# Issuing ScalarE's first four x loads ahead of its two sigmoids

## The chip, the cores and the metric

The kernel runs on the 8 cores of one Trainium2 chip, one batch element on each, with no exchange between cores. The metric is the device time of the slowest core in microseconds. Each core has five engines with their own instruction queues (TensorE, VectorE, ScalarE, GpSimd, and SP, which only issues transfers) and 16 DMA engines that serve the transfers of all queues.

## The reference, cut to what matters

```python
# x: (8, 2048, 1024); core b takes x[b]. All weights 1024 x 1024.
xg = gelu(x)                                  # tanh form
for each direction (fwd, bwd):
    xb = xg @ Wx + bx
    gate_x = sigmoid(xb @ Wgx + bgx);  gate_a = sigmoid(xb @ Wga + bga)
    a = gate_a * sigmoid(a_logit)             # a_logit: 1024 values
    xin = sqrt(1 - a*a) * (gate_x * xb)
    h = linear_scan(a, xin)                   # along the 2048 positions
    y_dir = h @ Wo + bo
y = (y_fwd + y_bwd)/2 + x
r = x + (gelu(y) @ ld_W + ld_b + x)
x1 = layernorm(r)
f = clip((x1 @ sign(weights).T) * scale + bias, -100, 100)
out = layernorm(x1 + f)
```

## The kernel before

Each core holds its x transposed: 1024 features as 8 chunks of 128 partitions, 2048 positions along the free axis. Weights are stored as 8 slabs, one for each output chunk o; a slab is 128 partitions by 1024 values, 512 KB in HBM as f32 and 256 KB in SBUF, because GpSimd's transfers cast to bf16 on the way.

A small builder writes one instruction list for each engine in program order. `bd.op(engine, ...)` appends an instruction with its semaphore waits, worked out from the buffers that it reads and writes. An engine executes its list in order, so where a line stands in the source sets what it is queued behind on its own engine, and nothing else. A transfer's issue is an instruction of the engine that issues it. Each kind of transfer (dW for GpSimd's weights, dX for SP's, dO for ScalarE's) cycles over 8 semaphores, and an issue waits until the transfer that used its semaphore before has landed (L101 to L105); so GpSimd's ninth weight slab waits for its first.

The start of the kernel is the part that the change touches.

- L251: SP loads `vecs` (52 KB: the biases and the two a_logit vectors).
- L253 and L257: ScalarE computes sigmoid(a_logit) for both directions, waiting for vecs. L261 to L283: small VectorE operations and memsets, the first ones waiting for vecs and for the sigmoids, since they write the same small tile.
- L287: GpSimd loads the eight Wxf slabs. `_wxb` (L294) issues the eight Wxb slabs behind them.
- L311, `p1_dma(i)`: loads half chunk i of x (i = 0 to 15; chunk i // 2, half i % 2; 128 x 1024 f32, 512 KB) into slot i % 8. Even i are issued by SP, odd i by ScalarE. L322 issues the first eight.
- L324 to L335: for each i, ScalarE computes Gelu of half chunk i into bf16 (L329), and then half chunk i + 8 is issued into the freed slot, by SP or ScalarE again. The even ones thus wait on SP for ScalarE's Gelu.

Below, x0 to x15 are these half chunks.

Then `p2_direction` runs for both directions: for each output chunk o, 32 matmuls of 128x512 (8 input chunks times 4 column blocks) and one eviction by ScalarE that adds a bias. The first group (o = 0) needs all 16 half chunks and so can end only behind the last Gelu; every later group has its inputs by then, and TensorE runs dense through this stage and the gates (`gates_direction`, with its scans on VectorE). After the gates come the output projections with their Wof and Wob slabs in a ring of eight (L481), the layer with ld_W, the layer norms and the last matrix, in two halves of the positions.

Of the kernel before, what the change touches and what calls it, by code (L numbers as in the profile page):

```python
# [7 lines left out]
AF = mybir.ActivationFunctionType  # L8
# [14 lines left out]
VCOL = {n: i * 8 for i, n in enumerate(VEC_NAMES)}  # L23
# [148 lines left out]
def build_program():  # L172
# [16 lines left out]
    vecs_sb = nc.alloc_sbuf_tensor("vecs_sb", [128, 8 * len(VEC_NAMES)], F32)  # L189
    dvec_sb = nc.alloc_sbuf_tensor("dvec_sb", [128, 48], F32)  # L190
    ones_sb = nc.alloc_sbuf_tensor("ones_sb", [128, 1], BF16)
    onesf_sb = nc.alloc_sbuf_tensor("onesf_sb", [1, 128], F32)
    onesb_sb = nc.alloc_sbuf_tensor("onesb_sb", [1, 128], BF16)
# [16 lines left out]
    bd = Builder(nc)  # L210
# [23 lines left out]
    vecsB = Buf("vecs")  # L234
    dvecB = Buf("dvec")
    onesB = Buf("ones")
# [10 lines left out]
    def ae_col(d, o):  # L247
# [2 lines left out]

    bd.op("sync", lambda e: e.dma_start(vecs_sb[:], vecs_hbm.ap()),  # L251
          writes=[vecsB], inc="dX", step=16)
    bd.op("scalar", lambda e: e.activation(dvec_sb[:, 0:8],  # L253
                                           vecs_sb[:, VCOL["af"]:VCOL["af"] + 8],
                                           AF.Sigmoid),
          reads=[vecsB], writes=[dvecB], inc="sc")
    bd.op("scalar", lambda e: e.activation(dvec_sb[:, 8:16],  # L257
                                           vecs_sb[:, VCOL["ab"]:VCOL["ab"] + 8],
                                           AF.Sigmoid),
          reads=[vecsB], writes=[dvecB], inc="sc")  # L260
    bd.op("vector", lambda e: e.tensor_add(dvec_sb[:, 16:24],  # L261
                                           vecs_sb[:, VCOL["bof"]:VCOL["bof"] + 8],
                                           vecs_sb[:, VCOL["bob"]:VCOL["bob"] + 8]),
          reads=[vecsB], writes=[dvecB], inc="dv")
    bd.op("vector", lambda e: e.tensor_scalar_mul(dvec_sb[:, 16:24],
                                                  dvec_sb[:, 16:24], 0.5),
          reads=[dvecB], writes=[dvecB], inc="dv")
    bd.op("vector", lambda e: e.tensor_scalar_mul(dvec_sb[:, 24:32],
                                                  vecs_sb[:, VCOL["fsc"]:VCOL["fsc"] + 8],
                                                  2.0),  # L270
          reads=[vecsB], writes=[dvecB], inc="dv")
    bd.op("vector", lambda e: e.tensor_scalar_add(dvec_sb[:, 32:40],
                                                  vecs_sb[:, VCOL["fbi"]:VCOL["fbi"] + 8],
                                                  100.0),
          reads=[vecsB], writes=[dvecB], inc="dv")
    bd.op("vector", lambda e: e.memset(dvec_sb[:, 40:41], 200.0),
          writes=[dvecB], inc="dv")
    bd.op("vector", lambda e: e.memset(ones_sb[:], 1.0), writes=[onesB], inc="dv")
    bd.op("vector", lambda e: e.memset(onesf_sb[:], 1.0), writes=[onesB], inc="dv")
    bd.op("vector", lambda e: e.memset(onesb_sb[:], 1.0), writes=[onesB], inc="dv")  # L280
    eps_ap = srows.ap()[0:1, 4096:4097]
    epsB = Buf("eps")
    bd.op("vector", lambda e: e.memset(eps_ap, EPS), writes=[epsB], inc="dv")  # L283
# [3 lines left out]
    for oc in range(CH):  # L287
# [4 lines left out]
              writes=[WxfS[oc]], inc="dW", step=16)  # L292
# [18 lines left out]
    def p1_dma(i):  # L311
        c, hh = i // 2, i % 2
        sl = i % 8
        eng, q = (("sync", "dX") if i % 2 == 0 else ("scalar", "dO"))
        bd.op(eng,
              lambda e, c=c, hh=hh, sl=sl:
              e.dma_start(xcP1_ap[sl],
                          x_hbm.ap()[c * 128:(c + 1) * 128,
                                     hh * 1024:(hh + 1) * 1024]),
              writes=[xcP1[sl]], inc=q, step=16)  # L320

    for i in range(8):  # L322
        p1_dma(i)
    for i in range(2 * CH):  # L324
        c, hh = i // 2, i % 2
        sl = i % 8
        bd.op("scalar",
              lambda e, c=c, hh=hh, sl=sl:
              e.activation(A1.ap()[:, c * 2048 + hh * 1024: c * 2048 + (hh + 1) * 1024],  # L329
                           xcP1_ap[sl], AF.Gelu_apprx_tanh),  # L330
              reads=[xcP1[sl]], writes=[xgH[c][hh]], inc="sc")
        if i + 8 < 2 * CH:
            p1_dma(i + 8)
        if i == 7 and wxb_load:
            wxb_load.pop(0)()  # L335
# [189 lines left out]
    for h in range(2):  # L525
        for q in range(2):
# [20 lines left out]
            for o in os_:  # L547
# [9 lines left out]
                for k in range(CH):  # L557
                    for t in range(2):
# [11 lines left out]
                      reads=[PS[slot], xc56[sl]], writes=[uB[sl % 2]], inc="dv")  # L570
# [5 lines left out]
                      reads=[uB[sl % 2], dvecB], writes=[g2[o * 2 + h]], inc="sc")  # L576
# [170 lines left out]
    for h in range(2):  # L747
# [8 lines left out]
        for o in range(CH):  # L756
# [16 lines left out]
            if h == 0 and sgn_q:  # L773
# [6 lines left out]
                  reads=[xc6[xsl]], writes=[uB[sl]], inc="sc")  # L780
# [5 lines left out]
                  reads=[PS[slot], uB[sl], vecsB], writes=[r1B[o]], inc="dv")  # L786
            if h == 0:
# [4 lines left out]
                      reads=[r1B[o]], writes=[rsqB[sl]], inc="sc")  # L792
# [47 lines left out]
    for h in range(2):  # L840
# [7 lines left out]
        for o in range(CH):  # L848
# [13 lines left out]
            if not bg and deferred:  # L862
                deferred.pop(0)()
                if o == CH - 1:
# [6 lines left out]
                  reads=[PS[slot], dvecB], writes=[uB[sl]], inc="sc")  # L871
# [4 lines left out]
                  reads=[uB[sl], dvecB], writes=[uB[sl]], inc="sc")  # L876
# [7 lines left out]
                  reads=[uB[sl], x1B[o]], writes=[r2B[o]] + war, inc="dv")  # L884
# [3 lines left out]
                  reads=[r2B[o]], writes=[r2bfB[o]], inc="dv")  # L888
# [117 lines left out]
```

How the kernel before makes its waits and increments, by code:

```python
        def thunk(e, wl=tuple(wl), emits=tuple(emits), tok=tok, step=step):  # L118
            for s, v in wl:
                e.wait_ge(sems[s], v)
            inst = None
            for em in emits:
                inst = em(e)
            if tok is not None:
                inst.then_inc(sems[tok[0]], step)
# [18 lines left out]
        def thunk(e, head=tuple(head), per=tuple(per), tiles=tuple(tiles),  # L144
                  tok=tok):
            for s, v in head:
                e.wait_ge(sems[s], v)
            inst = None
            for (lh, rh, oa, st, sp), wl in zip(tiles, per):
                for s, v in wl:
                    e.wait_ge(sems[s], v)
                inst = e.matmul(oa, lh, rh, start=st, stop=sp)
            inst.then_inc(sems[tok[0]], 1)
# [758 lines left out]
    def final_wait(e):  # L912
        for base in ("dO", "dX"):
            for j in range(Builder.DMA_POOL):
                nm = f"{base}{j}"
                if bd.counts.get(nm, 0):
                    e.wait_ge(bd.sems[nm], bd.counts[nm])
```

## Time and profile before

| | us |
|---|---|
| median of 3 runs (769.29, 769.69, 772.63) | 769.69 |
| the profiled execution | 767.42 |
| its span on the slowest core (core 3) | 765.9 |
| spans of the eight cores | 742.4 to 765.9 |
| TensorE busy, core 3 | 630.0 (82%) |
| ScalarE busy, core 3 | 354.2 (46%) |
| VectorE busy, core 3 | 330.6 (43%) |

The span is the time from the first to the last instruction on a core. All rows are of core 3 unless a group says another. In the page's strip of 40 slices each digit is the busy share of a slice of 19.1 us in tenths. "SPq" and "ACTq" mark instructions that issue transfers on SP and ScalarE; the time beside them is that of the issue and not of the transfer. A chain of waits is the work that ended last, followed back from the end, at each step to what released it.

### The profile page before, as it was taken

What the parts mean: (1) busy time and instruction counts of PE and PEld (TensorE: products, weight loads), DVE (VectorE), ACT (ScalarE), POOL (GpSimd) and SP (SyncE); (2) the same over time, 40 slices, a digit from 0 to 9 for tenths busy, and PEclk for the clock granted to TensorE, in tenths of its full rate; (3) what the DMA queues carried; (4) which work ended last, traced back from release to release, by engine and by line L of the source; (5) the groups of instructions that cost most, each with busy time, mean ns of one, the idle gap of its engine ahead of it and who ended that gap; (6) DMA issues with size and microseconds to landing.
All of it is one profiled execution on the core that took longest, in us unless ns stands there. A gap on an engine that the chain in (4) does not pass through costs nothing.

```text
span 765.9 us, 7244 instructions; the slowest of 8 cores (742.4 to 765.9 us)
## 1 busy us (share of the span) xinstructions
PE 630.0 (82%) x2720; PEld 264.3 (35%) x2720; DVE 330.6 (43%) x193; ACT 354.2 (46%) x262; POOL 48.7 (6%) x92
## 2 busy tenths in 40 slices
PE   0337999999999999999999979998995798775510
PEld 0003444444444444444444434443331243221100
DVE  0000000001776876768763211124469389475263
ACT  2333223334768778687761211124472567534710
POOL 2011000000000000000132111000000000000000
PEclk9999999999999999999999989998998989887855
DMA  8999000002222223222449996446630000012024
GB/s 160 196 211 147 2 1 1 0 1 28 42 42 34 37 42 42 39 31 40 69 65 200 219 222 111 117 134 196 221 110 1 0 1 1 37 73 111 0 73 146
DMA packets 23218, 61.34 MB, mean 80 GB/s; under 512 B 2704, under 2 KB 2704, under 8 KB 23184
## 3 DMA queue, kind: packets, MB, share of 16 engines
q0 software_dynamic: 12672, 23.07, 20.7%
q1 hardware_dynamic: 8208, 29.42, 12.6%
q10 hardware_dynamic: 2304, 8.39, 3.9%
q8 instruction: 22, 0.36, 0.2%
q14 instruction: 12, 0.10, 0.0%
HBM read 75.55 MB, written 8.39 MB: 110 GB/s over the span
## 4 chain that ended last, share of the span: by engine, by line
PE 65%; DMA 16%; DVE 9%; ACT 6%; issue 3%; ACTq 1%; DVEq 0%; SPq 0%; POOLq 0%
PE psA L152 35%; PE psB L152 30%; DMA A<-x 7%; DMA A<-Wof 4%; DVE A L719 2%; DMA out<-A 2%; DMA A<-Wob 2%; DVE A L712 2%; DVE A L783 1%; ACT A L868 1%; DVE A L683 1%; DMA A<-Wffn 1%; DVE srows L611 1%; DVE A L690 1%; ACT srows L614 1%
## 5 line engine op out<-in xcount | busy, mean ns | idle before, releaser
L152 PE MATMUL psA<-A 128*128 128x512 bf16 x1536 | 367.0, 397 | 73.4 <-ACT A L329 33.7
L152 PEld LDWEIGHTS psA<-A 128*128 128x128 bf16 x1536 | 151.7, 101 | 283.3 <-issue 121.5
L152 PE MATMUL psB<-A 128*128 128x512 bf16 x1024 | 228.6, 382 | 0.8 <-DVE A L568 0.8
L152 PEld LDWEIGHTS psB<-A 128*128 128x128 bf16 x1024 | 100.6, 98 | 124.1 <-issue 5.3
L429 DVE TENSOR_SCALAR A<-A,dvec_sb 128x2048 f32<-128x2048 f32 x16 | 20.6, 1286 | 183.4 <-ACT A L425 183.4
L440 DVE TENSOR_TENSOR A<-A 128x2048 f32<-128x2048 f32 x16 | 36.7, 2292 | 51.0 <-ACT A L433 51.0
L573 ACT ACTIVATE A<-A,dvec_sb 128x1024 bf16<-128x1024 f32 x16 | 18.4, 1149 | 76.2 <-DVE A L568 76.2
L425 ACT ACTIVATE A<-psB,vecs_sb 128x2048 f32<-128x2048 f32 x16 | 31.5, 1968 | 32.0 <-PE psB L152 32.0
L152 PE MATMUL psB<-A,ones_sb 128*1 128x512 bf16 x128 | 33.8, 394 | 14.0 <-ACT A L894 11.3
L431 ACT ACTIVATE A<-A 128x2048 f32<-128x2048 f32 x16 | 30.6, 1911 | 23.8 <-DVE A L429 23.8
L568 DVE SCALAR_TENSOR_TENSOR A<-psA,A 128x1024 f32<-128x1024 f32 x8 | 9.8, 1225 | 66.1 <-PE psA L152 53.8
L438 DVE TENSOR_TENSOR A<-A 128x2048 f32<-128x2048 f32 x16 | 36.6, 2284 | 0.0
L452 DVE TENSOR_TENSOR_SCAN A<-A 128x2048 bf16<-128x2048 f32 x8 | 35.4, 4425 | 0.9 <-DVE A L440 0.2
L446 DVE TENSOR_TENSOR_SCAN A<-A 128x2048 bf16<-128x2048 f32 x8 | 35.4, 4425 | 0.8
L356 ACT ACTIVATE A<-psB,vecs_sb 128x2048 bf16<-128x2048 f32 x8 | 15.7, 1968 | 41.7 <-PE psB L152 41.7
L329 ACT ACTIVATE A<-A 128x1024 bf16<-128x1024 f32 x16 | 16.6, 1054 | 34.7 <-DMA A<-x 32.7
L868 ACT ACTIVATE A<-psA,dvec_sb 128x1024 f32<-128x1024 f32 x16 | 19.2, 1199 | 28.9 <-DVE A L719 18.2
L356 ACT ACTIVATE A<-psA,vecs_sb 128x2048 bf16<-128x2048 f32 x8 | 15.7, 1968 | 35.8 <-PE psA L152 35.8
L421 ACT ACTIVATE A<-psA,vecs_sb 128x2048 f32<-128x2048 f32 x16 | 31.5, 1969 | 0.2
L433 ACT ACTIVATE A<-A 128x2048 f32<-128x2048 f32 x16 | 30.6, 1911 | 0.2
L783 DVE SCALAR_TENSOR_TENSOR A<-psA,vecs_sb,A 128x1024 bf16<-128x1024 f32 x16 | 20.4, 1280 | 21.1 <-ACT A L778 12.6
L880 DVE SCALAR_TENSOR_TENSOR A<-A 128x1024 f32<-128x1024 f32 x16 | 19.6, 1222 | 20.7 <-ACT A L874 20.7
(54 smaller groups left out, 341.5 us busy)
## 6 DMA issues: line engine op xcount, KB each, us to landing
A<-x SPq DMA_DIRECT2D x40, 512.0 KB, 6.9
A<-x ACTq DMA_DIRECT2D x8, 512.0 KB, 24.0
A<-Wof POOLq DMA_DIRECT2D x16, 256.0 KB, 9.0
A<-Wob POOLq DMA_DIRECT2D x16, 256.0 KB, 11.5
A<-Wffn SPq DMA_DIRECT2D x8, 512.0 KB, 5.6
out<-A ACTq DMA_DIRECT2D x8, 512.0 KB, 4.1
out<-A SPq DMA_DIRECT2D x8, 512.0 KB, 3.9
A<-Wxf POOLq DMA_DIRECT2D x8, 256.0 KB, 30.7
```

Source lines behind the costliest of these rows:

```text
L152: inst = e.matmul(oa, lh, rh, start=st, stop=sp)
L356: e.activation(xb_arena.ap()[:, o * 2048:(o + 1) * 2048], pst.ap()[:], AF.Identity, bias=vcol(bias_name, o)),
L421: e.activation(gx_ap[p], psA.ap()[:], AF.Sigmoid, bias=vcol(bgx_name, o)),
L425: e.activation(ga_ap[p], psB.ap()[:], AF.Sigmoid, bias=vcol(bga_name, o)),
L431: bd.op("scalar", lambda e, p=p: e.activation(tb_ap[p], ab_ap[p], AF.Square), reads=[abB[p]], writes=[tbB[p]], inc="sc")
L433: bd.op("scalar", lambda e, p=p: e.activation(tb_ap[p], tb_ap[p], AF.Sqrt, bias=1.0, scale=-1.0), reads=[tbB[p]], writes=[tbB[p]], inc="sc")
L438: e.tensor_mul(gx_ap[p], gx_ap[p], xb_arena.ap()[:, o * 2048:(o + 1) * 2048]),
L440: bd.op("vector", lambda e, p=p: e.tensor_mul(gx_ap[p], gx_ap[p], tb_ap[p]), reads=[gxB[p], tbB[p]], writes=[gxB[p]], inc="dv")
L446: e.tensor_tensor_scan(hview, ab_ap[p], gx_ap[p], 0.0, ALU.mult, ALU.add),
L452: e.tensor_tensor_scan(hview[:, ::-1], ab_ap[p][:, ::-1], gx_ap[p][:, ::-1], 0.0, ALU.mult, ALU.add),
L783: e.scalar_tensor_tensor(r1view[:, o * 1024:(o + 1) * 1024], ps_ap(slot, 0, 1024), vcol("ldb", o), u_ap[sl], ALU.add, ALU.add),
L868: e.activation(u_ap[sl], ps_ap(slot, 0, 1024), AF.Relu, bias=dvec_sb[:, 32 + o:33 + o], scale=dvec_sb[:, 24 + o:25 + o]),
```

## The change

The block that clears `eps`, declares the weight and x buffers, lets GpSimd issue the eight Wxf slabs, defines `p1_dma` and issues the first eight x loads moves from behind the vecs-dependent sigmoids and small VectorE operations to right behind the issue of vecs. No instruction is added, removed or changed. On ScalarE the four issues of x1, x3, x5 and x7 now stand ahead of the two sigmoids. On VectorE one memset stands ahead of the first operation that waits. SP's and GpSimd's own orders stay what they were.

```diff
     bd.op("sync", lambda e: e.dma_start(vecs_sb[:], vecs_hbm.ap()),
           writes=[vecsB], inc="dX", step=16)
+    eps_ap = srows.ap()[0:1, 4096:4097]
+    epsB = Buf("eps")
+    bd.op("vector", lambda e: e.memset(eps_ap, EPS), writes=[epsB], inc="dv")
+
+    WxfS = rA4lo.new("Wxf", CH)
+    WxbS = rA4hi.new("Wxb", CH)
+    for oc in range(CH):
+        bd.op("gpsimd", ... dma_start(A4 slab oc <- w_hbm["Wxf"] slab oc) ...)
+
+    def _wxb(): ...
+    wxb_load = [_wxb]
+
+    xgH = ...; xcP1 = ...; xcP1_ap = ...
+
+    def p1_dma(i):
+        c, hh = i // 2, i % 2
+        sl = i % 8
+        eng, q = (("sync", "dX") if i % 2 == 0 else ("scalar", "dO"))
+        bd.op(eng, ... dma_start(xcP1_ap[sl], x chunk c, half hh) ...)
+
+    for i in range(8):
+        p1_dma(i)
     bd.op("scalar", lambda e: e.activation(dvec_sb[:, 0:8],
                                            vecs_sb[:, VCOL["af"]:VCOL["af"] + 8],
                                            AF.Sigmoid),
...
     bd.op("vector", lambda e: e.memset(onesb_sb[:], 1.0), writes=[onesB], inc="dv")
-    eps_ap = srows.ap()[0:1, 4096:4097]
...
-    for i in range(8):
-        p1_dma(i)
     for i in range(2 * CH):
         c, hh = i // 2, i % 2
         sl = i % 8
```

## Rows read from the trace of the kernel before

**Rows 1.** The page, busy tenths in 40 slices, core 3.
```profile
PE   0337999999999999999999979998995798775510
...
DMA  8999000002222223222449996446630000012024
```

**Rows 2.** Chain of waits from 0 to 120 us: start us, us, what.
```profile
1.07 2.47 DMA vecs_sb<-vecs
...
3.61 1.28 ACT L253
...
9.21 30.26 DMA A<-x
...
40.69 21.29 DMA A<-x
...
64.27 9.10 PE psB L152 x32
```

**Rows 3.** TensorE's waits from 64 to 460 us: total, times, longest, in us.
```profile
PE psA L152 <- DMA A<-Wof: 4.5, 1, 4.5
```

**Rows 4.** Timeline of SP and ScalarE to 20 us: start us, us, instruction.
```profile
2.91 2.70 SPq L317 DMA_DIRECT2D A<-x  x1
5.22 5.24 ACTq L317 DMA_DIRECT2D A<-x  x4
11.84 1.06 ACT L329 ACTIVATE A<-A 128x1024 bf16<-128x1024 f32 x1
12.97 0.33 SPq L317 DMA_DIRECT2D A<-x  x1
19.43 1.06 ACT L329 ACTIVATE A<-A 128x1024 bf16<-128x1024 f32 x1 [6.54 <-DMA A<-x]
```

**Rows 5.** DMA queues (packets, MB, share) in 2:7, 5:7, 2:10, 10:54, 52:54, 54:62.
```profile
q1 hardware_dynamic: 249, 0.48, 67.7%
...
q1 hardware_dynamic: 82, 0.33, 95.3%
...
q1 hardware_dynamic: 334, 0.77, 57.1%
...
q10 hardware_dynamic: 1007, 3.70, 34.7%
q0 software_dynamic: 1049, 1.92, 34.1%
q1 hardware_dynamic: 960, 3.48, 31.1%
...
q1 hardware_dynamic: 21, 0.06, 8.6%
...
q0 software_dynamic: 532, 0.97, 85.9%
q10 hardware_dynamic: 145, 0.50, 20.3%
```

**Rows 6.** GpSimd's timeline, the issue of its tenth slab: start us, us, instruction.
```profile
19.24 0.53 POOL L298 DMA_DIRECT2D A<-Wxb  x1 [3.85 <-DMA A<-Wxf]
```

**Rows 7.** The cores: span and mean granted clock.
```profile
core 1: 764.8 us, clock 0.936
```

**Rows 8.** Core 0: queue q10 in 51:56, and TensorE's longest wait in 380:560.
```profile
q10 hardware_dynamic: 152, 0.52, 27.8%
...
PE psA L152 <- DVE A L783: 6.5, 4, 3.8
```

**Rows 9.** Core 3, chain from 400 to 470 us, and TensorE's busy time and clock 452:462.
```profile
423.53 28.32 DMA A<-Wof
451.98 9.88 PE psA L152 x32
461.86 6.91 PE psB L152 x32
...
452.00:462.00 10.00, 10.00 (x34) 3.93 (x35) 0.00 (x0) 0.00 (x0) 0.53 (x1) 0.71 1.04 234
```

More of the change, by code:

```diff
@@ L252, in build_program @@
           writes=[vecsB], inc="dX", step=16)
[L253 to L280, printed above, removed]
     eps_ap = srows.ap()[0:1, 4096:4097]
@@ L323, in build_program @@
         p1_dma(i)
+    bd.op("scalar", lambda e: e.activation(dvec_sb[:, 0:8],
+                                           vecs_sb[:, VCOL["af"]:VCOL["af"] + 8],
+                                           AF.Sigmoid),
+          reads=[vecsB], writes=[dvecB], inc="sc")
+    bd.op("scalar", lambda e: e.activation(dvec_sb[:, 8:16],
+                                           vecs_sb[:, VCOL["ab"]:VCOL["ab"] + 8],
+                                           AF.Sigmoid),
+          reads=[vecsB], writes=[dvecB], inc="sc")
+    bd.op("vector", lambda e: e.tensor_add(dvec_sb[:, 16:24],
+                                           vecs_sb[:, VCOL["bof"]:VCOL["bof"] + 8],
+                                           vecs_sb[:, VCOL["bob"]:VCOL["bob"] + 8]),
+          reads=[vecsB], writes=[dvecB], inc="dv")
+    bd.op("vector", lambda e: e.tensor_scalar_mul(dvec_sb[:, 16:24],
+                                                  dvec_sb[:, 16:24], 0.5),
+          reads=[dvecB], writes=[dvecB], inc="dv")
+    bd.op("vector", lambda e: e.tensor_scalar_mul(dvec_sb[:, 24:32],
+                                                  vecs_sb[:, VCOL["fsc"]:VCOL["fsc"] + 8],
+                                                  2.0),
+          reads=[vecsB], writes=[dvecB], inc="dv")
+    bd.op("vector", lambda e: e.tensor_scalar_add(dvec_sb[:, 32:40],
+                                                  vecs_sb[:, VCOL["fbi"]:VCOL["fbi"] + 8],
+                                                  100.0),
+          reads=[vecsB], writes=[dvecB], inc="dv")
+    bd.op("vector", lambda e: e.memset(dvec_sb[:, 40:41], 200.0),
+          writes=[dvecB], inc="dv")
+    bd.op("vector", lambda e: e.memset(ones_sb[:], 1.0), writes=[onesB], inc="dv")
+    bd.op("vector", lambda e: e.memset(onesf_sb[:], 1.0), writes=[onesB], inc="dv")
+    bd.op("vector", lambda e: e.memset(onesb_sb[:], 1.0), writes=[onesB], inc="dv")
     for i in range(2 * CH):
```

## The prediction

> **What bounds the kernel now.** I read the page first. TensorE is at nine tenths or more from the fifth of the 40 slices on, but in the first three (57 us) at 0, 3 and 3 tenths while the DMA engines stand at 8 and 9 [rows 1]: the start is a transfer stage. The chain of waits says which transfers end it [rows 2]: vecs lands, ScalarE loads a table (1.28 us) and runs the sigmoids, issues x loads, the last of them at 9.21 us; that one (x7) takes 30.26 us to land; its Gelu releases x15's load into the same slot, issued at 40.69, 21.29 us to landing; then Gelu, one matmul pair, and from 64.27 us dense matmuls. After that TensorE's list of waits has nothing over 1 us up to 460 us but one wait of 4.5 us for a Wof slab [rows 3]. So what ends x15's landing earlier goes through to the end nearly whole.
>
> The timelines of the two issuing engines [rows 4] show the order that the diff changes. SP issues vecs at 1.07 [rows 2] and then x0, x2, x4 and x6, until 5.6 us (the fourth held 2.70 us). ScalarE's four issues (x1, x3, x5, x7) start only at 5.22, behind the second sigmoid, and take 5.24 us, until 10.46. Then the Gelu table, Gelu 0 at 11.84, and SP's x8 at 12.97.
>
> The queues by stretch [rows 5]: q1 is SP's, q10 ScalarE's, q0 GpSimd's weights. From 2 to 10 us q10 has no row: 4.8 us after ScalarE's first issue nothing of it has moved, because SP's backlog is ahead. From 10 to 54 us all three queues are busy for nearly equal shares (34.7, 34.1 and 31.1%). From 54 us q1 is empty, q10 still has 0.50 MB of x to move, and q0 takes 85.9% of the engines.
>
> **The change, part by part.** Nothing is removed or added; ScalarE's four x issues go ahead of the two sigmoids, and one VectorE memset ahead of VectorE's wait for them. SP's and GpSimd's own order stays: SP still has vecs first, GpSimd its eight Wxf slabs.
>
> Step 1, the issues: x1's moves from 5.22 to about 1.1 us, when SP's first runs. It no longer stands behind SP's four loads, so I expect q10's first packets near 2.5 instead of past 10 us.
>
> Step 2, the head of the transfer stage. With two x queues I let 2 to 7 us move no more x than one queue did (0.48 MB less 0.05 of vecs: 0.43), since a lone q1 already held the engines for 95.3% from 5 to 7 [rows 5]. From 7 to 10 q0 is active; one x queue of two moved 0.77 - 0.48 = 0.29 MB. As two of three they move at the rate of 10 to 54 us: (3.48 + 3.70) / 44 = 0.163 MB/us, 0.49 MB. At 10 us x has then moved 0.92 MB instead of 0.77 - 0.05 = 0.72: 0.20 MB ahead, 0.20 / 0.163 = 1.2 us.
>
> Step 3, the tail. Both x queues now begin together and carry eight loads each (4.19 MB), so they should end together, and the stretch in which one x queue faces q0 alone goes. It holds 0.50 MB and lasts from 54 to the landing at 61.98, 8.0 us; at 0.163 MB/us it is 3.1 us: 4.9 us saved. Some straggling stays: q1's own last 0.06 MB took the 2 us from 52 to 54 [rows 5], where its half of the rate needs 0.7, so I take 1.3 us off. Bounds of this step: nothing saved if the two still end 7 us apart, and the full 4.9.
>
> Step 4, what is delayed. ScalarE's sigmoids now wait for its own four issues. These end between 1.1 + 5.24 = 6.3 and, if they are held by the backlog just as long, 10.5 us. After them come table (1.28), two sigmoids (0.5), table (1.28): Gelu 0 starts between 9.5 and 13.6 us against 11.84. The late end costs nothing: x8 waits for Gelu 0 and would be issued at 14.7 instead of 12.97, but q1 then still has x2, x4 and x6 queued, 1.57 MB, 19 us at its 0.08 MB/us. Gelu 1, which waits for x1 until 19.43 us now, should come soon behind Gelu 0, and that frees later slots earlier. Without that cover it would be 1.8 us once. What else waits for the sigmoids: VectorE's small operations and L429, in the gates stage, which TensorE reaches only after the 15 dense groups that begin at 64.27. VectorE's moved memset hides there too; vecs itself is read by the first eviction, behind the whole stage. If vecs lands later because q10 competes with it, that falls in step 4's range.
>
> Step 5, weights. x moving sooner means weights moving later. Wxf slab 1 landed at 19.24 (GpSimd's reissue shows it [rows 6]) and is needed at 64.27; 45 us of cover. The total is the same, and the Wxb slabs are wanted only eight groups later, of 6.91 us each at full clock [rows 9]. Cost nothing.
>
> Sum on core 3: 1.2 + 4.9 - 1.3 = 4.8 us; its own execution 767.42 (span 765.9) becomes 762.6. The median of the three runs is 769.69, 2.3 above that execution, so the forecast is 769.69 - 4.8, about 764.9.
>
> Does it hold for the slowest core? Core 3 has the longest span, 765.9 us; the next, core 1, 764.8 [rows 7]. On the fast core 0 one x queue alone moves 0.52 MB from 51 to 56 us [rows 8]; at 0.163 MB/us that is 3.2 of the 5 us. With the same head and straggling it gains 1.2 + 1.8 - 1.3 = 1.7. So 2 to 5 us by core; the late cores have the longer tails and gain more, and one of them sets the time.
>
> The Trainium skill (DMA: Bandwidth & Descriptors, Queues, rings and completion order) says that each DMA engine takes turns between the queue rows that have work. The near-equal shares of 10 to 54 us agree with it, and by it the sum above stands. The same page (Issuing engines are not separate DMA queues) says that issuing from several engines saves only the issue time, since all share the same engines. Its view is the first rival: by it the time would be about 768.5.
>
> **The rivals.**
> Rival A, hidden transfers: the engines are full anyway, and the order changes little. For: DMA at 0.95 from 5 us on [rows 5], and 9 MB in 10 to 54 us alone. Against: those megabytes include the weights, which are not wanted yet, and their share is what the tail gives away. If q10 stays held behind q1 as before, just 4 us sooner, about half the head is won and no tail: 0.6 to 2 us, 768.5.
>
> Rival B, more gained. From 5 to 7 us one queue moved 166 GB/s at 95.3% [rows 5], while all three later move (3.70 + 1.92 + 3.48) / 44 = 207 with the same engines; q1 reads only the first halves of x's rows, q10 the second. If two x queues move 207 from 3 to 7 us as well, another 0.35 MB is ahead, 2.1 us, and with no straggle (1.3) the gain is 8.2: 761.5.
>
> Rival C, slower. At about 424 us the output-projection stage is transfer-bound. On core 3 a Wof slab issued at 423.53 lands 28.32 us later, TensorE waits 4.5 us, its clock falls to a mean of 0.71 over the next 10 us and the first group takes 9.88 instead of 6.91 us: 7.5 us in all [rows 9]. Core 0, early, waits for no slab there; its longest is for VectorE [rows 8]. If the late cores catch up with the early ones by 3 us, they ask memory for these slabs at the same time. Were the wait of the slowest core to double, with its clock, it gives back 7.5 us: 769.7 - 4.8 + 7.5 = 772.4, slower. It decides from 4.8 us of added wait and half-clock on. Against: each core's slab loads are released by its own TensorE, so most of the pattern shifts as one.
>
> **How the numbers follow.** Forecast case (gain of 3 to 7 us, 762.7 to 766.7) 0.58; rival A 0.22; rival B 0.10; rival C 0.10. 0.5% is 3.8 us, about what can be told from no change. Faster by more: three quarters of the first case plus all of B, 0.54. Slower by more needs rival C beyond 12 us of loss, or something unseen: 0.08. Within: 0.38. The forecast is near the bound, so I lean little. For 8 in 10 I take 760.5 (B's full size) to 770.5 (C at its decision point and the spread of the three runs); the likeliest case's own range is 762.7 to 766.7.
>
> **What would show it.** Step 1: q10 packets in the stretch 2 to 5 us, ScalarE's issues from about 1.1 us. Step 2: at least 0.85 MB of x by 10 us. Step 3: q1's and q10's last packets within 2 us of each other, x15 landed near 57, dense matmuls from 59.5 us on instead of 64.27. Step 4: Gelu 0 between 9.5 and 13.6 us, Gelu 1 right behind. Step 5: no TensorE wait for Wxf or Wxb. The forecast is wrong if the dense start moves under 2 us, or if it moves 5 and the wait for Wof (4.5 us on core 3) grows by as much.

## The result and the profile after

| | before | after |
|---|---|---|
| median of 10 runs, us | 769.11 (764.32 to 777.38) | 759.47 (755.46 to 762.19) |
| ratio, 95% interval | | 0.9881 (0.9851 to 0.9911) |
| the profiled execution, us | 767.42 | 761.14 |
| its slowest core, span | core 3, 765.9 | core 7, 759.6 |

The change gains 1.2%, about 9.6 us. The forecast was 764.9 in a range of 760.5 to 770.5: the sign is right, the size about double, and the time is outside the range by 1 us.

The chain of waits of the changed kernel, core 7, 0 to 80 us (start us, us, what), to set beside [rows 2]:

```profile
3.74 24.96 DMA A<-x
...
28.79 1.06 ACT A L329
...
29.92 20.19 DMA A<-x
...
53.35 8.05 PE psB L152 x32
```

The last x is now x14 on SP's queue, landed at 50.11 instead of x15 at 61.98, 11.9 us earlier. The dense stage starts at 53.35 instead of 64.27, 10.9 us earlier. The timeline to 20 us, for [rows 4]:

```profile
1.06 2.66 ACTq L289 DMA_DIRECT2D A<-x  x4
1.06 0.37 SPq L251 DMA_DIRECT2D vecs_sb<-vecs  x1
5.03 1.28 ACT L296 ACT_TABLE_LOAD   x1 [5.03 <-DMA vecs_sb<-vecs]
12.27 2.00 ACT L329 ACTIVATE A<-A 128x1024 bf16<-128x1024 f32 x2
```

ScalarE's four issues take 2.66 us and not 5.24; Gelu 0 and 1 run back to back at 12.27. SP's x0, issued at 1.49 us as before, now has its first packet at 5.38 us instead of 3.33: with ScalarE's queue ahead, it is SP's that starts late. The DMA queues of core 7 in 2:5, 5:7, 2:10, 10:44 and 44:50 us (packets, MB, share), for [rows 5]. As there, q1 is SP's queue, q10 ScalarE's and q0 the weights':

```profile
q10 hardware_dynamic: 77, 0.32, 55.9%
q1 hardware_dynamic: 144, 0.05, 23.0%
...
q10 hardware_dynamic: 87, 0.29, 61.9%
q1 hardware_dynamic: 53, 0.22, 26.4%
...
q10 hardware_dynamic: 255, 0.98, 49.9%
q1 hardware_dynamic: 287, 0.60, 27.5%
q0 software_dynamic: 55, 0.11, 12.1%
...
q0 software_dynamic: 912, 1.67, 37.5%
q10 hardware_dynamic: 886, 3.20, 32.0%
q1 hardware_dynamic: 910, 3.31, 31.8%
...
q1 hardware_dynamic: 99, 0.34, 30.0%
q10 hardware_dynamic: 11, 0.02, 0.9%
```

From these the 11.9 us split as follows, all against the x rate of before, 0.163 MB/us (0.05 MB of vecs is taken off):
- Head: by 10 us 0.98 + 0.60 - 0.05 = 1.53 MB of x have moved, against 0.72: 0.81 MB, 5.0 us.
- Middle: 3.20 + 3.31 = 6.51 MB in 34 us is 0.191 MB/us; at 0.163 it would have taken 39.9: 5.9 us.
- Tail: the last 0.36 MB take 6.1 us, 3.9 more than at that rate; before it was 4.9 more: 1.0 us.

But the span shrank by only 6.3 us. TensorE's waits of core 7 from 56 to 460 us, then the chain and TensorE's busy time and clock behind the wait, for [rows 3, 9]:

```profile
PE psA L152 <- DMA A<-Wof: 11.6, 1, 11.6
```
```profile
417.70 30.27 DMA A<-Wof
448.11 8.72 PE psA L152 x32
```
```profile
448.00:458.00 10.00, 9.89 (x39) 4.16 (x40) 0.00 (x0) 0.00 (x0) 1.06 (x2) 0.83 1.01 167
```

The wait for a Wof slab grew from 4.5 to 11.6 us on the slowest core. The clock loss behind it was no larger than before: the granted clock is 0.83 over these 10 us against 0.71, and the first group takes 8.72 us against 9.88. So 10.9 us of earlier start, less 7.1 of longer wait, plus 1.2 here and 1.0 on the first dense group (8.05 us against 9.10) make 6.0 of the 6.3.

### The profile page after: what moved, and what is told of

Its sections match the earlier page's. It is cut to its first block, busy times and chain, and to the rows that moved or that the text cites. A ratio compares the mean times of both kernels' runs of the same rounds, so it can differ in the third digit from the quotient of the medians.

```text
span 759.6 us, 7244 instructions; the slowest of 8 cores (733.4 to 759.6 us)
## 1 busy us (share of the span) xinstructions
PE 626.2 (82%) x2720; PEld 263.4 (35%) x2720; DVE 330.5 (44%) x193; ACT 353.6 (47%) x262; POOL 48.7 (6%) x92
## 4 chain that ended last, share of the span: by engine, by line
PE 62%; DMA 17%; DVE 9%; ACT 6%; issue 4%; SPq 0%; ACTq 0%; DVEq 0%; POOLq 0%
PE psA L152 32%; PE psB L152 30%; DMA A<-x 6%; DMA A<-Wof 4%; DMA A<-Wob 3%; DVE A L719 2%; DMA A<-Wffn 2%; DMA out<-A 2%; DVE A L783 2%; DVE A L712 2%; ACT A L868 1%; DVE A L683 1%; ACT A L778 1%; DVE srows L611 1%; DVE A L690 1%
## 5 line engine op out<-in xcount | busy, mean ns | idle before, releaser
L356 ACT ACTIVATE A<-psB,vecs_sb 128x2048 bf16<-128x2048 f32 x8 | 15.7, 1967 | 40.7 <-PE psB L152 40.7
L356 ACT ACTIVATE A<-psA,vecs_sb 128x2048 bf16<-128x2048 f32 x8 | 15.7, 1967 | 35.8 <-PE psA L152 35.8
L783 DVE SCALAR_TENSOR_TENSOR A<-psA,vecs_sb,A 128x1024 bf16<-128x1024 f32 x16 | 20.4, 1280 | 19.6 <-ACT A L778 12.8
```

What stands on the lines that cost most here:

```text
L356: e.activation(xb_arena.ap()[:, o * 2048:(o + 1) * 2048], pst.ap()[:], AF.Identity, bias=vcol(bias_name, o)),
L783: e.scalar_tensor_tensor(r1view[:, o * 1024:(o + 1) * 1024], ps_ap(slot, 0, 1024), vcol("ldb", o), u_ap[sl], ALU.add, ALU.add),
```

## The experiments

"First eviction" is the start of ScalarE's first L356, just behind the first matmul group: 64.37 us on core 3 before, 53.45 on core 7 after. Every core's times count from its own first instruction. Of two neighbouring cores (0 and 1, 2 and 3, and so on) one is mostly some us behind the other; below it is the late one.

### What the issue order does

**e1**: only x1 and x3 ahead of the sigmoids.

```diff
-    for i in range(8):
+    for i in (0, 1, 2, 3, 4, 6):
         p1_dma(i)
     ... (the two sigmoids)
+    for i in (5, 7):
+        p1_dma(i)
```


> The changed kernel, but only x1 and x3 are issued ahead of the sigmoids; x5 and x7 follow behind them. Theory 1 (what counts is that q10 has work from 2 us on, two loads are enough until the rest is issued near 7 us): first eviction of the slowest core near 53.5 us as in the changed kernel (53.45), x moved by 10 us about 1.5 MB. Rival (each of the four issues counts, as it keeps q10 deep): half of the gain, first eviction near 58 to 59 us.

One execution, 760.12 us; first evictions 49.1 to 52.5 us, 1.54 MB of x by 10 us on core 2. The whole gain is there with two of the four issues, as far as one execution tells. Theory 1 holds in this: what counts is that the second queue has work early, not how deep it is.

**e2** and **e10**: the kernel before, with SP's x4 and x6 (e2), or x2, x4 and x6 (e10), held until x0 has landed. **e11**: the kernel before with all Wxf loads held until Gelu 0.

```diff
     for i in range(8):
-        p1_dma(i)
+        p1_dma(i, after=[xcP1[0]] if i in (4, 6) else ())   # e2; e10: (2, 4, 6)
# e11
-    for oc in range(CH):
-        bd.op("gpsimd", ... Wxf slab oc ...)
...
+        if i == 0:
+            wxf_load(range(CH), after=[xgH[c][hh]])
```


> The kernel before, but SP issues x4 and x6 only once x0 has landed; ScalarE's four issues stay behind the sigmoids (5.2 us). Theory 1 (q10 stood still until 10 us because SP's four loads had filled the path that both share): q10's first packets come near 6.5 us instead of 10.5 and ScalarE's four issues take under 3 us instead of 5.2; first eviction between 56 and 61 us. Rival (q10's late start is due to ScalarE's own issue time and to memory): q10 still starts near 10 us, first eviction at 64 us or, with SP's loads delayed, later.

> The kernel before, but SP issues x2, x4 and x6 only once x0 has landed (one load of x on SP's queue when ScalarE issues its four at 5 us). With two loads on SP's queue, q10 still started at 9.8 us. Theory A (one SP load that waits for room ahead of it is enough to hold q10, and it was x2): q10's first packets come by 7 us. Theory B (something else holds q10 until about 10 us, such as GpSimd's weight issues of 1.5 to 5.9 us): q10 still starts at 9 to 10 us.

> The kernel before, but all of GpSimd's Wxf loads wait for Gelu 0 (about 11 us). Theory B (GpSimd's loads hold q10): ScalarE's four issues take under 3 us and q10's first packets come near 6 us. Theory A (SP's loads hold q10): q10 starts at 9 to 10 us as before, with x moved by 10 us higher only because q1 has the engines for itself, 1.0 MB or more.

The queues from 2 to 9 us, of e2, of e10 and of e11 (each its slowest core):

```profile
q1 hardware_dynamic: 302, 0.64, 58.5%
q0 software_dynamic: 76, 0.16, 16.6%
```
```profile
q1 hardware_dynamic: 287, 0.58, 60.7%
q0 software_dynamic: 148, 0.29, 32.4%
```
```profile
q1 hardware_dynamic: 319, 0.72, 79.6%
```

None has a q10 row, though ScalarE's first issue stood near 5 us in all three. q10's first packets came at 9.7 to 10.3 us (e2), 8.9 to 10.3 (e10) and 10.1 to 11.4 (e11). So neither the depth of SP's backlog, as I had written, nor the weights are needed to hold q10: with one load of SP's and the weights it starts late, and with SP's four loads and no weights too. That either of them is enough by itself is not excluded, since no run took away both. What all runs share is that an issue into engines that are already moving data sees its first packet 3.8 to 6.3 us later, and in the changed kernel, where ScalarE issues at 1.06 us, 1.1 to 2.0 us later. Why is open.

e2 ran at 765.5 us with first evictions at 54.4 to 58.6: holding SP back lets the two queues end within 3 us of each other. On its slowest core, core 2, the last x lands at 54.01, 8.0 us before 61.98. The head gives nothing (0.73 MB by 10 us), and 6.04 MB move from 10 to 44 us where core 3 before moved 5.50, worth 3.3 us; about 4.6 us are left for the tail. So e2 gains in the tail, but not there alone. e10 overdid it: 770.63 us, q1 ends last at 53.9 to 60.1. e11 ran at 766.76 us with first evictions at 53.3 to 58.4.

### Where the rate of x comes from

**e3**: both halves of a chunk on one queue, even chunks on SP, odd ones on ScalarE. **e5**: the same in the kernel before. **e4**: ScalarE's second halves four chunks away from SP's first halves. **e16**: Wxf slabs in the order 1, 0, 3, 2, ...

```diff
# e3, e5
-        eng, q = (("sync", "dX") if i % 2 == 0 else ("scalar", "dO"))
+        eng, q = (("sync", "dX") if c % 2 == 0 else ("scalar", "dO"))
# e4, in p1_dma and in the Gelu loop
-        c, hh = i // 2, i % 2
+        c, hh = (i // 2 + 4 * (i % 2)) % 8, i % 2
# e16, the Wxf loop
-    for oc in range(CH):
+    for oc in (1, 0, 3, 2, 5, 4, 7, 6):
```


> The changed kernel, but SP loads both halves of the even chunks and ScalarE both halves of the odd ones; order of slots and Gelus unchanged. Both queues read first halves at the same time, of different rows. Theory 2 (the middle stretch is faster than before, 0.191 against 0.163 MB/us of x, because the two halves of the same rows are read close together): x's rate from 10 to 44 us falls back to 0.16 to 0.17, first eviction of the slowest core at 57 us or later, and from 5 to 7 us the two queues move well under 256 GB/s. Rival (the rate comes from two balanced queues, whatever they read): rate 0.19, first eviction 53 to 54 us.

> The changed kernel, but ScalarE's queue loads the second halves of chunks 4, 5, 6, 7, 0, 1, 2, 3 while SP's loads the first halves of chunks 0 to 7 (and the Gelus follow that order). The queues read different halves, four chunks apart. The first matmul group then waits longer for its middle chunks and has more left at the end, up to 8 us, so it is judged by the landing of the last x, 50.1 us in the changed kernel. Theory 2 (same rows, close in time): x's rate from 10 to 44 us is 0.16 to 0.17, last x at 55 us or later. Rival (different halves are enough, the rows don't matter): 0.19 and 50 us.

> The kernel before, but SP loads both halves of the even chunks and ScalarE both of the odd ones. In the changed kernel this cost 3 to 5 us of x landing (49.6 to 55 on the slow cores), because both queues read the same half of different rows at a time. Theory (what makes x fast is two queues on different halves at once): here q1 alone at the start is as slow as before (166 GB/s from 5 to 7 us), and the middle rate is at most the 0.170 MB/us of before. Rival (by-chunk order is slow for another reason in the changed kernel only): rate 0.18 or more.

> The changed kernel with the Wxf slabs issued in the order 1, 0, 3, 2, 5, 4, 7, 6: the same bytes, but the weights read other columns at each time. Theory W (which columns the weights read beside x sets the rate of the middle): the rate from 10 to 40 us moves by 5% or more from 0.187 (slow cores) to either side. Rival H: it stays within 3%, last x at 49 to 50.5 us.

| one execution each | us | x by 10 us, MB | x rate, 10 to 44 us, MB/us | last x packet, latest core, us |
|---|---|---|---|---|
| after (core 7) | 761.14 | 1.53 | 0.191 | 50.0 |
| e4 (core 7) | 764.37 | 1.55 | 0.190 | 50.1 |
| e16 (core 5) | 761.85 | 1.55 | 0.187 | 50.4 |
| e3 (core 1) | 757.87 | 1.20 | 0.169 | 55.2 |
| e5 (core 2) | 769.5 | 0.92 | 0.201 | 52.0 |

e4 says that the rows don't matter: my theory 2 falls, its rival is right. e16 says that the weights' columns don't. In e3 the first x of each queue are the same half of different rows, and the head is smaller; the rate of the middle is too. But e5, the same assignment in the order of before, has the fastest middle of all. So the middle is not a simple matter of which queue reads which half. Nor did a queue run dry: on core 3 before and on core 7 after, no two packets that follow each other on q1 or on q10 start more than 0.4 us apart from 10 to 44 us.

The times do not follow the landing of x. e3 ran at 757.87 us, as fast as the changed kernel, though its late cores start their dense stage at 58.4 to 59.9 us and not at 52.8 to 53.8: its longest Wof waits are 4.2 to 6.3 us and not 5.8 to 11.6. e5, on the other side, has its last x packet at 52.0 us, where the kernel before has it at 62.8, and gains nothing. The Wof wait has a section of its own below. e4's first group waits for its middle chunks as expected (first evictions to 59.6 us), so it is judged by the landing alone.

**e13**, **e14** and **e15** hold all weights until Gelu 13: the changed kernel, the same by chunk, and the kernel before.

```diff
-    for oc in range(CH):
-        bd.op("gpsimd", ... Wxf slab oc ...)
...
-        if i == 7 and wxb_load:
-            wxb_load.pop(0)()
+        if i == 13:
+            wxf_load(range(CH), after=[xgH[c][hh]])
+            wxb_load.pop(0)()
```


> The changed kernel with all weight loads held until Gelu 13: x alone, SP reads first halves, ScalarE second halves. Theory H (two queues on different halves of the rows use the memory better): x moves at 0.25 MB/us or more from 5 us on, last x near 34 to 37 us. Rival W (the rates differ because of what the weights read beside them): the rate is as in e14, whatever it is.

> As e13, but SP loads both halves of the even chunks and ScalarE both of the odd ones, so that both queues read the same half at a time. Theory H: 0.17 to 0.20 MB/us, last x at 43 us or later. Rival W: the same rate as e13, within 5%.

> The kernel before (ScalarE's issues behind the sigmoids) with all weight loads held until Gelu 13. Theory H: q1 alone moves 0.166 MB/us until q10 starts near 10 us, then both together as in e13 (0.25), so that the last x is about 4 us behind e13's. Rival (the order of before is slow throughout): the rate after 10 us stays 10% under e13's.

The queues from 5 to 10 us, x alone, of e13, e14 and e15 (slowest cores 7, 5 and 7):

```profile
DMA packets 434, 1.58 MB, mean 315 GB/s; under 512 B 49, under 2 KB 49, under 8 KB 434
q10 hardware_dynamic: 241, 0.86, 63.0%
q1 hardware_dynamic: 193, 0.72, 36.9%
```
```profile
DMA packets 276, 1.02 MB, mean 203 GB/s; under 512 B 28, under 2 KB 28, under 8 KB 276
...
q10 hardware_dynamic: 161, 0.59, 53.5%
q1 hardware_dynamic: 115, 0.42, 33.7%
```
```profile
DMA packets 241, 0.91 MB, mean 181 GB/s; under 512 B 20, under 2 KB 20, under 8 KB 241
q1 hardware_dynamic: 241, 0.91, 93.8%
```

The engines are busy for 99.9, 87.2 and 93.8% of these 5 us, and yet they move 315, 203 and 181 GB/s. So the busy share does not tell the rate, and two x queues moved more than one. Theory H is not settled by this. In e14, core 5, q1 has its first x packet only at 6.8 us, so that 203 is in part the rate of one queue. On core 1 both queues are at work by 5 us. From 5 to 7 us, at first both on first halves, they are slow; from 9 to 10 us, when each has moved about one load (0.52 MB) or more and so both are mostly on second halves, they are fast. And one queue alone is not bound to 181: here e14, core 1, in 5:7 and in 9:10, then e15, core 7, in 9:10:

```profile
DMA packets 69, 0.24 MB, mean 119 GB/s; under 512 B 11, under 2 KB 11, under 8 KB 69
```
```profile
DMA packets 118, 0.41 MB, mean 406 GB/s; under 512 B 19, under 2 KB 19, under 8 KB 118
```
```profile
DMA packets 72, 0.28 MB, mean 279 GB/s; under 512 B 4, under 2 KB 4, under 8 KB 72
...
q1 hardware_dynamic: 72, 0.28, 86.7%
```

What is shown is that the assignment changes the head: by 10 us x had moved 1.16 to 1.71 MB on the cores of e14 and 1.81 to 2.13 on those of e13. From 10 us on they differ little (269 against 291 GB/s from 10 to 20 us), and their last x packets land at 34.2 and 35.5 us: theory H's price for the whole stage (43 us or later) was wrong. e15 ends at 39.0, 4.8 us behind e13, as forecast. They ran at 748.97, 754.39 and 758.0 us, which is not the price of x alone: in e13, core 7, TensorE waits 41.5 us for the first Wxf slab, held behind x.

The rate also swings within one kernel, with no edit. Core 3 before, 10 to 44 us in 40 slices of 0.85 us, busy tenths and rate:

```profile
DMA  9998999999898998999999999899997999999799
GB/s 96 137 186 137 308 323 349 347 275 183 159 190 164 198 195 205 270 318 294 222 154 190 147 181 164 157 161 171 157 140 173 166 258 345 313 188 147 111 123 140
```

At a busy share of 0.7 to 0.9 and more it lies between 96 and 349 GB/s. What sets these swings is open; with eight cores loading at once, the others' transfers are a candidate that no run tested.

### What the weights take, and the Wof wait

**e6**: only Wxf slab 0 early, slabs 1 to 7 and Wxb behind Gelu 9. **e7** and **e8**: the slabs of ld_W (Wld) loaded in the second half (h = 1) of the output projection instead of the first, in the changed kernel and in the one before. **e9**: e6 and e7 together. **e12**: e9 with e1's order.

```diff
# e6, e9, e12
+    wxf_load([0])
...
+        if i == 9:
+            wxf_load(range(1, CH), after=[xgH[c][hh]])
+            wxb_load.pop(0)()
# e7, e8, e9, e12
-                wld_slab_load()
+                if h == 1:
+                    wld_slab_load()
```


> The changed kernel, but GpSimd issues only Wxf slab 0 at the start; slabs 1 to 7 and then Wxb wait for Gelu 9. If the weights' third of the transfer engines is what x still pays for, x moves at the 0.256 MB/us that two queues reached alone from 5 to 7 us until Gelu 9, and its last half lands near 38 to 42 us instead of 50.1; first eviction of the slowest core 41 to 45 us, no new wait for Wxf slab 1 beyond 3 us, time 759.5 - 8 to 12 = 748 to 752. Rival: memory and not the queues' turns limits x (rate stays 0.19), last x at 47 to 50 us and the weights then come late: 757 to 762.

> The changed kernel, but the eight Wld slabs are loaded in the second half (h = 1) of the output projection instead of the first. Theory (TensorE's wait for Wof, 4.5 us before and 11.6 after on the slowest core, comes from too many transfers between 388 and 450 us, and gives back what the start gained): the wait falls under 1 us on all cores, time near 750 (759.5 less 11.6 and some 2 to 3 of half clock on the slowest core, but the other cores had 6 to 7 us of it: 749 to 752). Rival (the wait comes from a single late slab or from the x reloads, not from the amount): the wait stays over 4 us, time 757 or more.

> The kernel before, with the Wld slabs moved in the same way. If the wait for Wof (4.5 us plus 3 of half clock) is taken away here too, 769.3 becomes about 762, and the distance to e7_wld_late is the whole 10.9 us by which the change brings the dense stage forward (762 against 751). Rival: the distance is 9 to 10 us as between the two kernels without this edit, so the wait gave nothing back.

> The changed kernel with both edits: x ahead of the weights, and the Wld slabs in h = 1. The gains add, since one is at the start and the other at 390 to 450 us: 759.5 - 10 - 9 = 740, between 737 and 744. Rival: the earlier start is given back elsewhere (a wait for Wxb or Wgxf, whose loads come later): 748 to 750.

> Kernel e9 (x ahead of the weights, Wld late) with only x1 and x3 issued ahead of the sigmoids, as in e1, whose x rate was 0.199 instead of 0.187 MB/us on the slow cores. If that rate is due to the order, the first eviction comes 1 to 2 us before e9's 42.8 and the time is 735; if it was one execution's luck, 736.6 again.

| | median us | ratio to before, 95% | first eviction, latest core | longest Wof wait |
|---|---|---|---|---|
| e6 | 742.86 | 0.969 (0.961 to 0.977) | 43.04 | 5.6 |
| e7 | 748.09 | 0.973 (0.965 to 0.982) | 53.49 | none |
| e8 | 758.43 | 0.988 (0.984 to 0.991) | 65.33 | none |
| e9 | 736.59 | 0.958 (0.950 to 0.967) | 42.84 | none |
| e12 | 736.41 | 0.957 (0.950 to 0.964) | 41.86 | none |

Each ratio is to runs of the kernel before that were made beside it (median 767.58 us, for e12 771.85).

e6, core 1, chain (start us, us, what) and queues from 10 to 34 us:

```profile
24.99 14.15 DMA A<-x
...
42.38 8.51 PE psB L152 x32
```
```profile
q1 hardware_dynamic: 975, 3.53, 49.1%
q10 hardware_dynamic: 874, 3.16, 42.8%
q0 software_dynamic: 106, 0.18, 6.2%
```

Without the weights beside it x moves at (3.53 + 3.16) / 24 = 0.279 MB/us, and the time falls by more than forecast (742.9 against 748 to 752). The weights' share was a real cost of the stage. The first eviction of the latest core comes at 43.04 us instead of 53.81, 10.8 us earlier; most of the rest of the 16.6 us goes with the Wof wait, whose longest is 5.6 us in this execution and 11.6 in that of the changed kernel. Where that wait is absent (e7 to e9), the same edit is worth 11.5 us (748.09 to 736.59). In e7, core 2, and e9, core 5, TensorE's list of waits up to 505 us holds one line each; no Wof is in it:

```profile
PE psA L152 <- DVE A L784: 4.5, 1, 4.5
```
```profile
PE psA L152 <- DVE A L788: 4.3, 1, 4.3
```

None of the eight cores has a Wof wait in e7, e8, e9 or e12. So the Wof wait comes from the amount of transfers in its stage, as the theory had it. Taking it away gains 11.4 us after (759.47 to 748.09) and 10.7 before (769.11 to 758.43). The change is worth 10.3 us without the wait and 9.6 with it: by the medians 0.7 us was given back, against the 7.1 us by which the wait differs between the two profiled executions. The bound is loose: e7 has four runs from 744.5 to 756.3 us, and the interval of its ratio alone is 6.4 us wide to either side. e9 is the best kernel: 736.6 us; e12's 736.4 is the same.

The wait varies from execution to execution, and goes with how close neighbouring cores are (first evictions, then Wof waits, us):

| | cores 0, 1 | 2, 3 | 4, 5 | 6, 7 |
|---|---|---|---|---|
| before | 58.7, 63.9: 0, 4.7 | 58.0, 64.4: 3.3, 4.5 | 58.9, 64.1: 0, 3.7 | 65.7, 62.1: 4.8, 0 |
| after | 51.9, 53.8: 0, 6.9 | 53.0, 51.6: 7.3, 3.6 | 50.1, 52.8: 0, 5.8 | 51.6, 53.5: 0, 11.6 |
| e5 | 51.7, 54.9: 0, 8.3 | 52.8, 53.7: 10.3, 12.3 | 54.6, 51.8: 13.3, 0.6 | 53.2, 52.3: 12.0, 2.8 |

In each pair the later core waits longer, and with 1 to 3 us between them longer than with 4 to 6. The pattern holds over all 14 profiled executions that load the Wld slabs in the first half, 56 pairs: where the two first evictions are at most 3.2 us apart, the longer of the two waits is 5.1 to 14.1 us; where they are 4.2 us or more apart, 0 to 5.1. The changed order also brings the cores of a pair closer, from 3.5 to 6.4 us apart to 1.4 to 2.7, and that goes with the growth of its waits. In e5 nothing of an earlier start is left: its dense stage starts 9 us earlier than before on average over the cores (11.6 from slowest core to slowest core), and the execution ends at 769.5. The Wof wait takes 5.8 of these 11.6 us, a longer wait for VectorE's L783 (14.7 against 11.8 us in all) 2.9; the rest was not traced. That the pairs share memory bandwidth in the Wof stage is inferred from this pattern, and it supposes that two neighbours start together; no run changed only the distance between two cores.

## Why the prediction was wrong

- "What ends x15's landing earlier goes through to the end nearly whole": held where the Wof wait is gone: from e8 to e7 the latest core's first eviction moves by 11.8 us (65.33 to 53.49) and the time by 10.3. With the wait in place the two profiled executions show 6.3 of 10.9.
- Step 1: held in the trace (q10 has packets from 2.2 to 3.1 us). Its reason, "because SP's backlog is ahead", is not borne out: with a backlog of one load instead of four (e10) q10 starts as late.
- Step 2 is the step that failed, in both its terms. "With two x queues I let 2 to 7 us move no more x than one queue did": 0.83 MB moved against 0.43 (0.32 + 0.05 and 0.29 + 0.22, less 0.05 of vecs). I had read 95.3% busy engines as full; e13 and e15 show engines that are busy for 99.9 and 93.8% and move 315 and 181 GB/s, with two x queues and with one. The head was 5.0 us and not 1.2. And I let the rate of 10 to 54 us stand, as though the engines' turns set it: it rose to 0.191 MB/us, 5.9 us that no step had. That both terms were wrong is shown; why two queues that start together move more is not.
- Step 3, the tail: 4.9 - 1.3 = 3.6 us forecast, 1.0 measured. The queues do not end together, and the step's own sign (last packets within 2 us) failed: q10 got ahead in the head and ends at 45.0 us, q1 at 49.6. In e2, with both ending within 3 us, the tail gives about 4.6 us, so the mechanism exists.
- Step 4: held. Gelu 0 at 12.27, in the range of 9.5 to 13.6, with Gelu 1 right behind.
- Step 5: held. TensorE waits for no Wxf or Wxb slab from 56 us on.
- The sum of 4.8 us was the sum of a head too small by 3.8, a middle of 0 for 5.9 and a tail too large by 2.6.
- Rival B had the right mechanism for the head, with its size from rows ([rows 5], 207 against 166 GB/s): 207 GB/s from 3 to 7 us are 0.83 MB, what did move. That its 761.5 is only 2 us off the time is partly luck: it had 3.3 us of head for 5.0, no middle for 5.9 and 4.9 of tail for 1.0. It got 0.10 since I held the share of busy time for the stronger evidence. The range ended at its full size and left nothing for a rate that stays higher.
- Rival A is refuted. The Trainium skill's rule behind it (DMA: Bandwidth & Descriptors, Issuing engines are not separate DMA queues), that a second issuing engine saves only issue time, does not describe this stage: the issues moved 4.2 us and x landed 11.9 us earlier.
- Rival C was seen at its place (11.6 instead of 4.5 us), but did not decide.

What stays open: why the middle runs at 0.187 to 0.191 MB/us after and 0.163 to 0.170 before on the late cores (half of the 11.9 us). e4 rules out the rows, e16 the weights' columns; e3 and e5 move it in opposite directions with one and the same edit. That it hangs on how far apart the queues are is a guess; no run isolated it.

## What to carry to other kernels

When a stage is bound by transfers, the busy share of the DMA engines says little; read the GB/s of each stretch, and where they differ at the same share, expect an issue order to change the rate itself. Put what the compute waits for on the queues first, on all of them, and hold back what is wanted later: holding the weights back was worth 16.6 us more (759.47 to 742.86; 11.5 with the Wof wait gone), the change itself 9.6. Here a stage whose transfers just kept up waited longer when neighbouring cores came closer together; take load out of such a stage before tuning what is ahead of it.

## What the runs showed of the hardware

- One hardware queue alone moved 181 GB/s from 5 to 10 us at 93.8% busy engines, but 279 in the last of these us (e15, core 7); two queues on different halves of the rows moved 315 at 99.9% (e13, core 7).
- At a busy share near full the rate of one core swung between 96 and 349 GB/s within 34 us (before, core 3).
- ScalarE's queue had its first packet 1.1 to 2.2 us after its issue where that stood at 1.06 us, and 3.8 to 6.3 us after it where it stood near 5 us behind other transfers, whoever's they were (e10: one x load and weights; e11: x alone). SP's x0, issued at 1.49 us, waited until 5.38 in the changed kernel and until 3.33 before.
- The issue itself is stretched too: in the changed kernel ScalarE's four took 2.66 us from 1.06 us on, and 2.9 to 5.2 from about 5 us on (slowest core of each run in the order of before).
